# Attention over eight heads: the value products of a step, issued behind the first or the second pair of heads of the next step

### Which function is being tuned?

```python
def _L1_conv_ref(x, gn_scale, gn_bias, w_qkv, b_qkv, w_proj, b_proj):
    ...
    xn = group_norm(xf, gn_scale, gn_bias)
    qkv = jnp.einsum('oc,bct->bot', w_qkv, xn) + b_qkv[None, :, None]
    dh = c // NUM_HEADS                                  # 32
    qkv = qkv.reshape(b * NUM_HEADS, 3 * dh, t)          # t = 1024 positions
    q, k, v = jnp.split(qkv, 3, axis=1)
    scale = dh ** (-0.25)
    logits = jnp.einsum('bct,bcs->bts', q * scale, k * scale)
    weight = jax.nn.softmax(logits.astype(jnp.float32), axis=-1).astype(logits.dtype)
    attn = jnp.einsum('bts,bcs->bct', weight, v)
    attn = attn.reshape(b, c, t)
    out = jnp.einsum('oc,bct->bot', w_proj, attn) + b_proj[None, :, None]
    return (xf + out).reshape(b, c, h, w)
```

### What does the change do?

The value products of step n - 1 were issued by TensorE behind the logits and maximum products of pair 0 of step n; now they are issued behind those of pair 1 of step n. The other engines' programs are not touched, nor are the sums, which stand where they stood in the list. The last step of the last image issues its own value products behind those of the step before it, in the same half step.

```diff
             def step(b, n, pair):
                 logits(b, n, pair)
                 for half_step in maxima_at(b, n, pair):
                     max_products(*half_step)
-                if pair == 0 and (b or n):
+                if pair == 1 and (b or n):
 
                     values(*((b, n - 1) if n else (b - 1, STEPS - 1)))
                 if b == IMAGES - 1 and n == STEPS - 1 and pair == 1:
                     values(b, n)
```

### What does the profiler show before the change?

The page is one execution under the profiler, slowest core; times in us unless marked ns, Lnnn a source line. Parts: engine busy times, 40 slices in busy tenths (PEclk is TensorE's granted clock), DMA queues, the critical chain, the costliest instruction groups (busy, mean ns, idle before and its releaser), DMA issues.

```text
span 644.9 us, 7735 instructions; the slowest of 8 cores (627.5 to 644.9 us)
## 1 busy us (share of the span) xinstructions
PE 544.1 (84%) x3024; PEld 261.1 (40%) x3024; DVE 446.9 (69%) x661; ACT 211.0 (33%) x371; POOL 242.8 (38%) x117
## 2 busy tenths in 40 slices
PE   3896977999787997979996967798699989884995
PEld 1554453454233453433453423554344333352431
DVE  0567659558779498686896688777846869773576
ACT  1220100345343443634430344153455631123031
POOL 5000200267385267484473237425655840000000
PEclk9997865788776887978996987798679999978899
DMA  8200350170000350000620000000000000000001
GB/s 241 94 2 4 79 119 1 40 157 2 1 1 2 80 117 1 2 1 2 144 52 0 2 0 1 1 1 1 0 2 1 0 2 1 33 33 0 1 0 66
DMA packets 10069, 20.61 MB, mean 32 GB/s; under 512 B 2288, under 2 KB 3184, under 8 KB 10032
## 3 DMA queue, kind: packets, MB, share of 16 engines
q1 hardware_dynamic: 9024, 18.06, 11.2%
q10 hardware_dynamic: 720, 1.26, 0.9%
q0 software_dynamic: 288, 0.79, 0.6%
HBM read 5.36 MB, written 2.10 MB: 12 GB/s over the span
## 4 chain that ended last, share of the span: by engine, by line
PE 54%; DVE 28%; issue 12%; DMA 3%; ACT 2%; POOL 1%; ACTq 0%; POOLq 0%; DVEq 0%
PE ps L1061 17%; PE ps L1089 9%; DVE mxh L712 8%; PE ps L1126 8%; PE ps L1111 7%; DVE total L735 4%; PE ps L1326 3%; PE ps L1137 2%; DVE att L737 2%; DVE st L592 2%; DVE stat L720 2%; PE ps L1316 2%; DMA ident<-in_ident 1%; PE ps L1220 1%; PE ps L1285 1%
## 5 line engine op out<-in xcount | busy, mean ns | idle before, releaser
L517 POOL TENSOR_TENSOR acc<-acc,prob 128x1024 f32<-128x1024 f32 x80 | 189.4, 2390 | 72.4 <-ACT prob L960 72.4
L960 ACT ACTIVATE prob<-ps 128x512 f32<-128x512 f32 x256 | 138.8, 594 | 208.9 <-PE ps L1089 208.6
L712 DVE TENSOR_REDUCE mxh<-ps 128x1 f32<-128x512 f32 x256 | 161.4, 681 | 46.2 <-PE ps L1111 45.1
L1111 PE MATMUL ps<-ks,qs 96*128 96x512 f32 x256 | 106.6, 497 | 41.4 <-DVE mxh L712 37.6
L1089 PE MATMUL ps<-qs,ks 97*128 97x512 f32 x256 | 117.7, 534 | 5.1 <-ACT prob L960 4.8
L513 POOL TENSOR_TENSOR acc<-prob 128x1024 f32<-128x1024 f32 x16 | 37.8, 2368 | 141.4 <-ACT prob L960 141.4
L1111 PEld LDWEIGHTS ps<-ks,qs 96*128 96x128 f32 x256 | 59.2, 232 | 70.9 <-DVE mxh L712 56.1
L1089 PEld LDWEIGHTS ps<-qs,ks 97*128 97x128 f32 x256 | 49.6, 216 | 84.3 <-ACT prob L960 49.3
L1126 PE MATMUL ps<-prob,vo 128*32 128x512 f32 x512 | 80.6, 707 | 0.9 <-ACT prob L960 0.9
L526 POOL TENSOR_TENSOR rstd<-gve,minus_half 128x2 f32<-128x2 f32 x6 | 4.2, 700 | 123.5 <-DVE gve L619 123.5
L1061 PE MATMUL ps<-xn,wqk 128*128 128x512 f32 x64 | 36.9, 719 | 2.1 <-DVE xn L637 1.1
(11 more groups left out here) (142 smaller groups left out, 577.6 us busy)
## 6 DMA issues: line engine op xcount, KB each, us to landing
qs<-hi SPq DMA_DIRECT2D x28, 128.0 KB, 2.4
ks<-hi SPq DMA_DIRECT2D x28, 128.0 KB, 2.4
stream<-in_x SPq DMA_DIRECT2D x4, 512.0 KB, 10.6
out<-xn SPq DMA_DIRECT2D x4, 512.0 KB, 2.6
qs<-lo SPq DMA_DIRECT2D x14, 128.0 KB, 2.4
ks<-lo SPq DMA_DIRECT2D x14, 128.0 KB, 2.4
wqk<-in_wqk SPq DMA_DIRECT2D x1, 512.0 KB, 8.6
wkv<-in_wkv SPq DMA_DIRECT2D x1, 512.0 KB, 11.4
```

Of the source, the lines that this page charges most:

```text
L517: pool.tensor_tensor(acc[:, heads, :], acc[:, heads, :], prob[:, now, heads, :], ALU.add)\
L712: dve.tensor_reduce(mxh[:, k, e:e + 1], ps[:, max_bank(b, at), :], AX_X, ALU.max, negate=True).then_inc(max_ok.sem, 1)
L960: act.activation(prob[:, at % PROBS, h, :], ps[:, k % 2, :], ACT.Exp).then_inc(p_ok.sem, 1)
L1111: pe.matmul(ps[:, max_bank(b, k), :], qs[0:STACK, u, head, (s // 2) * P:(s // 2 + 1) * P], ks[0:STACK, (u // 2) * Q4 + head, e * HALF:(e + ...
```

### How fast was the old version?

| what | before |
|---|---|
| time, median of 3 | 641.9 us |
| span of the profiled execution, slowest core (core 2) | 644.9 us |
| spans of the eight cores | 627.5 to 644.9 us |
| PE busy | 544.1 us (84%) |
| DVE busy | 446.9 us (69%) |
| ACT busy | 211.0 us (33%) |
| POOL busy | 242.8 us (38%) |
| chain that ended last | PE 54%, DVE 28%, issue 12%, DMA 3%, ACT 2% |
| value products, L1126 | 512 records, 80.6 us busy, 124.0 to 525.0 us |
| copies of `unit_out`, L968 and L972 | 8 of each, about 0.6 us each |

### What happened to the run time?

New time over old: 1.0418, so slower.

The changed kernel takes 667.7 us, median of 4 runs (665.43 to 668.38), against 644.94 us for the kernel before on the same chip (639.41 to 649.98): ratio 1.0418, 95% interval 1.0384 to 1.0452. It is slower by about 4%.

The account below looks back on a forecast made before the run. Inside a unit the chain was taken to run almost entirely on TensorE. Side work 2 us plus unit ends 9.7 minus 4.5 absorbed gave about +7 us: 649 us, range 641 to 657.

Parts of the forecast that it names:

- an ordinary step keeps its length: Inside a unit on TensorE: the change only moves a 0.30 us gap before logits from one pair to the other.
- 6 x 0.30 = about 2 us: Side work in TensorE's list fills fewer gaps after the change: some 6 more left open, 0.30 us each.
- The ends of units: At five sums behind pair 0, TensorE idles 1.9 us each for ScalarE's copies and an exponential: 9.7 us before absorption.
- The copies that hold the exponentials back at unit ends: ScalarE's two copies, 0.60 us each, wait for the last value products and delay pair 1's exponentials, needed by the next logits.
- The waits for maxima would absorb part: TensorE already waits 36.5 us for VectorE's maxima, and its idling lets VectorE catch up: 4 to 5 us taken off.
- The strongest way to the other side: Maxima waits swallow both cost terms; pair 1's maximum products, issued 1.00 us earlier, feed VectorE sooner: about 638 us.

### Why was the prediction wrong?

The change was forecast to cost about 7 us (649 us, range 641 to 657). The kernel took 667.7 us, ratio 1.0418. The direction was right; the time lies outside the range.

**The main cause.** The value products (attention weights times v, about 1 us of TensorE in each step) lost their place as a filler, and in the steps that cost time there was nothing to fill where they went. Between the logits of pair 0 and those of pair 1 TensorE has a hole: it needs ScalarE's first exponential before it can go on. The value products behind pair 0 covered this hole. Behind pair 1 they cover the next hole, in front of the following step, unless TensorE has side work there (products of other layers, projections) that covers it already. It has in 29 of the 63 places, 26 of them apart from the ends of units, and there the value products only come on top. With the value products moved in these 26 steps alone, the kernel took 658.5 us against 640.3 (ratio 1.0287), about two thirds of the rise. With GpSimd's additions cut short the same 26 steps took it from 584.4 to 604.0 us. Moved in the 32 steps without such side work they cost 1.5 us with short additions, by the lengths of the steps.

**The step that failed: "an ordinary step keeps its length", with "6 x 0.30 = about 2 us" for side work.** The first half holds for plain steps, which grew by less than 0.1 us with short additions. The second half does not. The 6 itself is right: side work stands behind pair 1 in 30 steps and behind pair 0 in 24. And side work behind pair 0 does give back what was assumed, 0.5 us in steps 4 and 12 of image 0. But the price of an open hole, 0.30 us, was read from a stretch in which TensorE had maximum products (those for the row maxima, which also fill part of a hole) and ScalarE nothing but exponentials. Most of the 26 steps grew by 0.3 to 1.2 us. In step 27 of image 1 a copy of 1.02 us stands ahead of the exponentials, and the step went from 4.31 to 5.50 us; step 29 has no such copy and still grew by 0.80 us, and neither has maximum products. How much each of these two adds in the other steps no run separates. The term was 2 us; the 26 steps measured 18.9 us with short additions and 21.4 us with whole ones, by the lengths of the steps.

**The ends of units: the mechanism was there, but not at its full size at all five.** A unit is 8 steps of four heads; at its end ScalarE copies the summed value products and the softmax sums out of PSUM, and so holds the next exponentials back. Forecast were 1.9 us at each of five, 9.7 us, of which 4 to 5 us would be absorbed. The trace shows the wait as described, 1.70 us of TensorE behind the two copies, at two of the five, in front of steps 9 and 25 of image 0. Moved alone with short additions, the five steps grew by 1.8, 1.8, 1.3, 0.4 and 0.7 us and all steps together by 8.0 us. With whole additions the kernel took 642.0 us against 640.0 (ratio 1.0031), so more was absorbed than forecast. That it was not the main term shows in the reverse too: with the unit ends put back, the changed kernel stayed at 668.6 us.

**The copies that hold the exponentials back at unit ends.** With the copies made behind the exponentials of pair 1 the changed kernel took 670.9 us, no less than without. The logits still waited 9.1 us for exponentials in 14 waits, seven of them in the last ten steps of image 1, which are rich in side work. The same edit makes the divisions start later, and TensorE's waits for maxima rose to 50.8 us from 41.9, so it doesn't give the cost of this wait by itself.

**The waits for maxima would absorb part.** They did not absorb the larger term: 41.3 us in the changed kernel for 36.5 us before, over the stretch of the steps. The hole in front of the logits is time in which VectorE gets no new maximum products either; that it therefore gives nothing back is argued, not shown by a run.

**The strongest way to the other side**, maxima fed earlier to VectorE for about 638 us, did not show: with all but the unit ends moved, 668.6 us.

**A rival for the main cause, refuted as that.** In the changed kernel a join of VectorE (it puts the maxima together, and takes 0.17 us undisturbed) took 6.7 us on all eight cores and another 5.7 to 5.8 us on four, in runs of GpSimd's additions. With the additions cut to 32 columns the change still cost 27.2 us (584.4 to 611.6), so these collisions are not the main cause. They may well be the rest of the rise: all places but the unit ends moved gave ratio 1.0436, the 26 steps alone 1.0287, so the 32 steps without side work add about 10 us with whole additions (an estimate from these ratios) and 1.5 us with short ones. They move with every reordering: when the unit ends were put back, a division of 7.3 us stood on six of the eight cores instead of two, and the join of 5.7 to 5.8 us on all eight instead of four. That this is what absorbed the unit ends in the full kernel is argued, not shown by a run of its own.

### What carries over to other kernels?

Before moving a block that an engine could run at any time, ask which hole it fills now, and price that hole at the places where it is longest (here where another engine has extra work in front of what is waited for, or where nothing else fills it), not in the plain stretch. A filler belongs in the half of the step in which nothing else stands between a product and the one that needs its result; next to other independent work it fills nothing. When a shift of a few us changes where two engines collide, compare the lengths of like steps, and take the collisions out of both kernels for a comparison.

### What was not expected of the hardware?

GpSimd's additions cost the kernel about 61 us: with 32 columns in place of 512 the kernel before went from 646.0 to 584.4 us. In the profiled executions VectorE's busy time went from 446.9 to 390.5 us at the same 661 instructions, so much of it is VectorE held up and what waits for it. TensorE's busy time fell too, from 544.1 to 525.1 us at the same 3024 matmuls, and its mean granted clock rose from 0.851 to 0.890; how the 61 us divide between the two is not shown. The mean of a join of 128x16 was 1808 ns with whole additions and 172 ns with short ones (groups of VectorE's instructions, kernel before and kernel before with short additions):

```profile
L720 DVE TENSOR_TENSOR stat<-mxh 128x16 fp32r<-128x16 f32 x8 | 14.5, 1808 | 0.2
```
```profile
L721 DVE TENSOR_TENSOR stat<-mxh 128x16 fp32r<-128x16 f32 x8 | 1.4, 172 | 0.2
```

The Trainium skill, page "SBUF — State Buffer", section "SBUF: two separate sides", says that a VectorE instruction with two SBUF inputs and a GpSimd instruction that reads SBUF share one pair of ports: whichever starts first has it for its whole instruction, and the other is blocked. By that rule, the traces agree in kind: the join has two such inputs and ended 0.04 us after GpSimd's run. But it lasted 6.74 us where one of the seven additions takes 2.34 us (16.36 / 7), so it let more than one addition pass; in the kernel before, on core 5, a join that fell into such a run took 0.55 us. What decides between the two is open.
